# W leads the loads of a gated scan kernel; its last quarter is split where it lies and turned by two transposing transfers

### What is the reference?

```python
xn = (x - mean(x)) / sqrt(var(x) + 1e-5)            # over the last axis
z = sigmoid(einsum('btd,ed->bte', xn, Wz) + bz)
h_tilde = einsum('btd,ed->bte', xn, Wh) + bh
# h_t = (1 - z_t + 1e-8) * h_(t-1) + z_t * h_tilde_t, along t
h = scan(1 - z + 1e-8, z * h_tilde)
x_q = (xn.astype(bfloat16) / s_in).astype(float8_e4m3fn)
k_q = (kernel / s_k).astype(float8_e4m3fn)
y = bfloat16((x_q @ k_q) * (s_in * s_k)) + bias
out = x + h + y
```

### What does the change do?

The loads come in another order: the first quarter of Wz and of Wh is issued right behind tile 0 and tile 1 of x, half from SyncE and half from ScalarE, and tile 3 and the second quarter of Wh come later. Group 2 is loaded ahead of the scales and the 8-bit kernel, and group 3 behind the first transposing transfers. The last quarter of W is no longer scaled in place, turned on TensorE and split from PSUM: ScalarE scales it into a fp16 high part, VectorE writes the low part, both in the buffer `n_q[:, 1]`, and two transposing transfers put them into `w_hi` and `w_lo`, for which step 3 waits. The first `cast_q` of group 1 waits for them too. The orders of all engines up to step 3 are rewritten.

```diff
         w_turned = sem("w_turned")
+        w_part_ready = sem("w_part_ready")
+        w_low_part_ready = sem("w_low_part_ready")
+        w_part_turned = sem("w_part_turned")
         w_hi_ready = sem("w_hi_ready")
...
+        def w_part(low):
+
+            return n_q[:, 1, 2 * low:2 * low + 2].bitcast(F16)
+
         def b_of(s, tiles=slice(0, TT)):
...
                 sp.dma_start_transpose(to[:, 1, tiles].rearrange("p t k c -> p (t k) c"), flat(of[:, 1, tiles])).then_inc(turned, 16)
+
+            def turn_w_part(low, ready):
+                eb = EB - 1
+                to = (w_hi, w_lo)[low][:, :, :, eb * P:(eb + 1) * P].rearrange("p w k c -> p (w k) c")
+                sp.wait_ge(ready, 2)
+                sp.dma_start_transpose(to, flat(w_part(low))).then_inc(w_part_turned, 16)
...
             load_tile(0)
+            load_w(0, 0, 1, range(QUADS // 2))
             load_tile(1)
-            load_w(0, 0, 1, range(QUADS // 2))
+            load_w(1, 0, 1, range(QUADS // 2))
             load_tile(2)
+            load_w(0, 1, 2)
             load_tile(3)
-            load_w(0, 1, 2)
-            load_w(1, 1, 2)
             for rows, line in ((gate_rows[0:EB], bz_in), (gate_rows[EB:2 * EB], bh_in), (bias_row16[:], bias_in)):
...
                              line.rearrange("(i b e) -> b i e", i=QUADS, b=EB)).then_inc(rows_loaded, 16)
+            load_w(1, 1, 2)
             load_tile(4)
...
             load_tile(7)
+            load_group(2)
             sp.dma_start(scales[:, 0:1], s_in_in.rearrange("(a b) -> a b", a=1).to_broadcast([P, 1])).then_inc(scales_loaded, 16)
...
             sp.dma_start(kern[:], kern_in.rearrange("(k p) e -> p k e", p=P)).then_inc(kern_loaded, 16)
-            load_group(2)
             for s in range(STEPS):
...
                 if s == 1:
+                    turn_w_part(0, w_part_ready)
+                    turn_w_part(1, w_low_part_ready)
                     turn_first(x_hi, n_hi, n_hi_ready, 2, 0, first_hi_turned)
...
                     turn_first(x_lo, n_lo, n_lo_ready, 2, 1, first_lo_turned)
+                    load_group(X_SLOTS)
                 if s % EB == 1 and 2 <= s // EB + 1 < G:
...
                         load_again(g)
-                if s % EB == 0 and s // EB + 3 < G:
+                if s % EB == 0 and X_SLOTS < s // EB + 3 < G:
                     load_group(s // EB + 3)
...
             tile(1)
-            scales_of(2)
             scale_w(1, 0)
-            normalise(2)
+            tile(2)
             tile(3)
...
             scale_w(1, 2)
+            scales_of(6, 2)
+            gate(0)
+            normalise(6)
+            normalise(7)
             second_low_part(4)
-            scales_of(6, 2)
-            scale_w(0, 3)
-            gate(0)
-            scale_w(1, 3)
-            normalise(6)
+            second_low_part(5)
             gate(1)
-            second_low_part(5)
+            gate(2)
             scales_of(8, 2)
-            normalise(7)
             normalise(8)
             normalise(9)
-            gate(2)
             for s in range(EB - 1, LAST):
...
         def _(act):
-            for w, quad in ((0, 2), (0, 3), (1, 0), (1, 1), (1, 2), (1, 3)):
-                act.dma_start(wnat[quad_parts(quad), 0, w], w_rows(w, quad)[:, 0]).then_inc(w_loaded[w][0], 16)
-
+            def load_w(w):
+                for quad in range(QUADS // 2, QUADS):
+                    act.dma_start(wnat[quad_parts(quad), 0, w], w_rows(w, quad)[:, 0]).then_inc(w_loaded[w][0], 16)
+
+            load_w(0)
+            load_w(1)
             act.wait_ge(consts_ready, 3)
...
                 act.wait_ge(w_loaded[w][min(eb, 2)], QUADS * 16)
-                nc.scalar.activation(n_q[:, w, eb], wnat[:, eb, w], ACT.Abs,
+                nc.scalar.activation(n_bf[:, BF_SLOTS - 1 - w - 2 * (eb % 2)], wnat[:, eb, w], ACT.Abs,
                                      accum_out=row_sum[:, w, eb:eb + 1]).then_inc(row_sums_ready, 1)
...
+            def scale_and_split_w(w):
+                eb = EB - 1
+                act.wait_ge(row_inv_ready, eb + 2)
+                nc.scalar.activation(w_part(0)[:, w], wnat[:, eb, w], ACT.Copy,
+                                     scale=row_inv[:, w, eb:eb + 1]).then_inc(w_part_ready, 1)
+
             def to_bf(t):
...
                 act.wait_ge(n_f8_ready, t + 1)
-                if i == 0 and g >= 2:
+                if i == 0 and g == 1:
+                    act.wait_ge(w_part_turned, 2 * 16)
+                elif i == 0 and g >= 2:
                     act.wait_ge(q_turned[g % 2], g // 2 * 16)
...
             sum_rows(1, 0)
+            to_bf(0)
             first_high_part(0)
-            to_bf(0)
+            split_w(0, 0)
             first_high_part(1)
-            split_w(0, 0)
+            split_w(1, 0)
+            sum_rows(0, 1)
+            sum_rows(1, 1)
             to_bf(1)
-            sum_rows(0, 1)
-            split_w(1, 0)
-            sum_rows(1, 1)
-            to_bf(2)
             first_high_part(2)
             scale_w(0, 1)
+            scale_w(1, 1)
             first_high_part(3)
-            scale_w(1, 1)
+            split_w(0, 1)
             sum_rows(0, 2)
-            split_w(0, 1)
+            split_w(1, 1)
+            sum_rows(0, 3)
             sum_rows(1, 2)
-            sum_rows(0, 3)
+            sum_rows(1, 3)
+            gate(0)
+            scale_and_split_w(0)
+            to_bf(2)
             high_part(4)
-            sum_rows(1, 3)
-            split_w(1, 1)
+            split_w(0, 2)
+            scale_and_split_w(1)
+            high_part(5)
             to_bf(3)
             to_bf(4)
-            gate(0)
-            split_w(0, 2)
+            split_w(1, 2)
+            high_part(6)
             gate(1)
-            split_w(1, 2)
+            high_part(7)
             to_bf(5)
-            high_part(5)
+            gate(2)
             to_bf(6)
-            split_w(0, 3)
-            high_part(6)
-            gate(2)
-            split_w(1, 3)
-            high_part(7)
             to_bf(7)
...
             def scale_rows(eb):
-                dve.wait_ge(row_sums_ready, 2 * eb + 2)
+
+                dve.wait_ge(row_sums_ready, (2, 4, 7, 8)[eb])
                 row_scale(eb, slice(0, 2)).then_inc(row_inv_ready, 1)
...
                 v.tensor_tensor(w_lo[:, w, :, cut], w_bank(w, eb), w_hi[:, w, :, cut], ALU.subtract).then_inc(w_lo_ready, 1)
+
+            def scale_and_split_w_lo(w):
+                eb = EB - 1
+                dve.wait_ge(w_part_ready, w + 1)
+                v.scalar_tensor_tensor(w_part(1)[:, w], wnat[:, eb, w], row_inv[:, w, eb:eb + 1],
+                                       w_part(0)[:, w], ALU.mult, ALU.subtract).then_inc(w_low_part_ready, 1)
...
             measure(1)
+            scale_first_rows(0)
             first_normalise()
-            measure(2)
-            scale_first_rows(0)
             scale_first_w()
             scale_first_rows(1)
-            measure(3)
+            measure(2)
             first_low_part(0)
             split_w_lo(0, 0)
+            measure(3)
+            split_w_lo(1, 0)
             first_low_part(1)
-            split_w_lo(1, 0)
+            scale_rows(1)
             row_unscale(0)
...
             v.tensor_copy(bias_row[:], bias_row16[:]).then_inc(bias_row_ready, 1)
-            scale_rows(1)
-            measure(4)
-            measure(5)
+            first_low_part(2)
             dve.wait_ge(cols_turned, 1)
             v.tensor_copy(cols[:], ph[:, 3, 0, 0:3 * EB]).then_inc(cols_ready, 1)
-            first_low_part(2)
-            first_low_part(3)
+            measure(4)
             dve.wait_ge(cols_ready, 1)
...
             scale_bh(1)
+            measure(5)
+            first_low_part(3)
             split_w_lo(0, 1)
+            split_w_lo(1, 1)
             scale_rows(2)
+            scale_rows(3)
             measure(6)
             measure(7)
-            split_w_lo(1, 1)
-            scale_rows(3)
+            scale_and_split_w_lo(0)
+            gate(0)
+            split_w_lo(0, 2)
+            scale_and_split_w_lo(1)
+            scan(0)
+            split_w_lo(1, 2)
+            scale_bh(2)
+            scale_bh(3)
+            measure(8)
+            gate(1)
+            low_part(6)
+            low_part(7)
+            scan(1)
+            measure(9)
+            gate(2)
             dve.wait_ge(scales_loaded, 2 * 16)
...
             chain(v.tensor_scalar(is_safe[:], s_square[:], SAFE_S_IN_SQUARED, None, ALU.is_ge))
-            split_w_lo(0, 2)
-            gate(0)
-            measure(8)
-            scan(0)
-            split_w_lo(1, 2)
-            scale_bh(2)
-            measure(9)
-            gate(1)
-            split_w_lo(0, 3)
-            scan(1)
-            low_part(6)
-            split_w_lo(1, 3)
-            scale_bh(3)
-            low_part(7)
-            gate(2)
             scan(2)
...
                 else:
```

(31 more changed lines are left out.)

### What did one profiled run look like?

How to read it: one execution, slowest core, us unless ns; L and a number is a source line. 1 busy time by engine, 2 the same in 40 slices (tenths; PEclk the granted TensorE clock), 3 DMA queues, 4 the chain that set the end, 5 groups by cost and what they waited for, 6 DMA issues and landing times.

```text
span 408.8 us, 6629 instructions
## 1 busy us (share of the span) xinstructions
PE 400.6 (98%) x1962; PEld 191.9 (47%) x1962; DVE 337.8 (83%) x510; ACT 334.5 (82%) x549; POOL 264.0 (65%) x398
## 2 busy tenths in 40 slices
PE   8999999999999999999999999999999999999993
PEld 7754444444444444444444444444444444444453
DVE  5888899998878878878888887787888889997665
ACT  4897877887787787788788799988798799998572
POOL 5685687687765666666576576576666667565354
PEclk9999999999999999999999999999999999999998
DMA  8986438849998999999799999998998999999845
GB/s 224 263 224 168 78 53 206 161 136 197 201 228 156 241 159 205 202 185 238 144 252 142 210 248 209 232 200 189 197 235 168 257 162 207 234 211 208 156 103 102
DMA packets 176372, 77.55 MB, mean 190 GB/s; under 512 B 103116, under 2 KB 167116, under 8 KB 176332
## 3 DMA queue, kind: packets, MB, share of 16 engines
q1 hardware_dynamic: 174956, 76.44, 90.7%
q10 hardware_dynamic: 1376, 0.66, 0.6%
HBM read 36.18 MB, written 16.78 MB: 130 GB/s over the span
## 4 chain that ended last, share of the span: by engine, by line
PE 92%; SPq 3%; DMA 1%; ACT 1%; DVE 1%; issue 1%; DVEq 0%
PE py L1082 14%; PE pz L1064 13%; PE pz L1065 13%; PE pz L1070 13%; PE ph L1070 13%; PE ph L1065 13%; PE ph L1064 13%; SPq L348 2%; DMA w_natural<-in_L_attn_Wh_dram 1%; SPq L344 1%; DVE h_first L938 0%; ACT n_q L597 0%; PE py L1050 0%; ACT n_bf L629 0%; ACT w_hi L602 0%
## 5 line engine op out<-in xcount | busy, mean ns | idle before, releaser
L532 POOL TENSOR_SCALAR a<-a 128x512 f32<-128x512 f32 x63 | 41.7, 662 | 88.6 <-ACT a L676 87.7
L1064 PE MATMUL ph<-x_hi,w_hi 128*128 128x512 f16 (+1 forms) x256 | 95.9, 376 | 0.0
L1064 PE MATMUL pz<-x_hi,w_hi 128*128 128x512 f16 (+1 forms) x256 | 95.8, 376 | 0.0
L1065 PE MATMUL ph<-x_hi,w_lo 128*128 128x512 f16 (+1 forms) x256 | 95.8, 376 | 0.0
L1065 PE MATMUL pz<-x_hi,w_lo 128*128 128x512 f16 (+1 forms) x256 | 95.8, 376 | 0.0
L527 POOL TENSOR_TENSOR out_sb<-out_sb,x_again 128x512 f32<-128x512 f32 x56 | 86.5, 1551 | 13.2 <-DMA x_again<-in_L_attn_x_dram 7.2
L671 ACT ACTIVATE z<-pz,cols,unscale 128x512 f32<-128x512 f32 x63 | 48.8, 775 | 47.0 <-PE pz L1070 47.0
L845 DVE TENSOR_TENSOR n_lo<-xn,n_hi 128x512 f16<-128x512 f32 x58 | 43.3, 747 | 33.2 <-ACT n_hi L611 33.2
L1070 PE MATMUL ph<-x_lo,w_hi 128*128 128x512 f16 (+1 forms) x264 | 66.1, 373 | 0.0
L1070 PE MATMUL pz<-x_lo,w_hi 128*128 128x512 f16 (+1 forms) x264 | 66.0, 373 | 0.0
L1082 PE MATMUL py<-x_q,kq 128*128 128x512 bf16 x256 | 64.1, 379 | 0.0
(11 more groups left out here) (105 smaller groups left out, 525.9 us busy)
## 6 DMA issues: line engine op xcount, KB each, us to landing
x_ring<-in_L_attn_x_dram SPq DMA_DIRECT2D x14, 1024.0 KB, 8.2
x_again<-in_L_attn_x_dram SPq DMA_DIRECT2D x56, 256.0 KB, 5.2
out_dram<-out_sb SPq DMA_DIRECT2D x56, 256.0 KB, 5.0
x_ring<-in_L_attn_x_dram SPq DMA_DIRECT2D x16, 256.0 KB, 4.9
out_dram<-x_ring SPq DMA_DIRECT2D x4, 256.0 KB, 4.1
w_natural<-in_L_attn_Wz_dram SPq DMA_DIRECT2D x4, 128.0 KB, 3.5
w_natural<-in_L_attn_Wh_dram SPq DMA_DIRECT2D x4, 128.0 KB, 3.8
kern<-in_L_ffn_kernel_dram SPq DMA_DIRECT2D x1, 512.0 KB, 4.4
```

The source lines that it names most:

```text
L1064: pe.matmul(dst, w_hi[:, w, kb, cut], x_hi[:, slot, tiles, kb], start=(kb == 0), stop=False)
L1065: pe.matmul(dst, w_lo[:, w, kb, cut], x_hi[:, slot, tiles, kb], start=False, stop=False)
```

### What were the times without the change?

| what | value |
|---|---|
| time, median of 3 (lowest to highest) | 410.67 us (410.11 to 410.79) |
| the profiled execution: its time, its span | 410.58 us, 408.8 us |
| TensorE busy in the span | 400.6 us (98%) |
| VectorE, ScalarE, GpSimd busy | 337.8, 334.5, 264.0 us |
| TensorE busy from 45 to 395 us | 350.00 of 350.00 us |
| TensorE busy from 10 to 30 us | 19.58 of 20.00 us |
| ScalarE busy from 20 to 30 us | 9.85 of 10.00 us |
| granted clock of TensorE, 0 to 395 us | 1.00 |

### Did it help?

Run time stayed within half a per cent, up by 0.27%.

The changed kernel takes 411.65 us (median of 12, 411.44 to 412.92) against 410.65 us for the kernel before (12 runs beside it, 410.11 to 411.08). The ratio is 1.0027 with a 95% interval of 1.0020 to 1.0035, so the change makes the kernel slower by about 1.0 us. The profiled execution took 412.32 us with a span of 410.5 us. That is 0.67 us above the median. Tile 1 landed later in it than in the two profiled executions of the experiments that kept its place behind W (measured at 7.42 us against 6.41 and 6.84 us), which goes the same way, but the other executions of the changed kernel left no trace.

A forecast was written before the change was run, and what follows sets the result against it. TensorE was taken to bound the kernel. Two removed turns (1.26 us) plus the start (0.7 us) less waits (0.6 us) gave about 1.4 us, from 410.67 to 409.3 us, range 408.0 to 411.3 us.

The forecast's parts named there:

- I take 0.7 us for the start: At the start, leading with W, half its bytes over SyncE's queue, ends ScalarE's idling for Wh earlier: 0.7 us gained.
- The removed turns: Before step 3, taking two turns of W's last quarter off TensorE saves 0.63 us each, 1.26 us less.
- The term for waits: At W's third quarter, before step 3, waits on scaling and on ScalarE's split take back 0.6 us.
- the first wait: TensorE, now ahead, reaches the turn of W's third quarter before its rows are scaled; part of the 0.6 us.
- The second: ScalarE's casts stand ahead of the third quarter's second split, which step 2 needs; part of the 0.6 us.
- The transposing transfers: Issued at about 22 and 25 us, taking about 4.3 us each, landing by 30 us; no wait at step 3.
- My way to the slower side: Second transposing transfer lands 2 us or more late for step 3; Wh's late second quarter stalls ScalarE another microsecond: about 412.0 us.

### Why was the prediction wrong?

The prediction was 409.3 us, faster by 1.4 us, with a range of 408.0 to 411.3 us. The kernel took 411.65 us, slower by 1.0 us and outside the range.

**The main cause of the loss is that tile 1 of x now lands behind the first loads of W, and that VectorE's in-order queue stops the whole start for it.** In the trace of the changed kernel tile 1 is measured at 7.42 us instead of 4.92 us, and the normalise of tile 0, which stands behind that measure, begins at 8.67 us instead of 5.74 us. With only the load of tile 1 put back ahead of W the kernel took 410.35 us, 1.30 us less. With only the normalise of tile 0 moved ahead of that measure it took 410.89 us. With both it took 410.30 us, barely below the first, so the load order carries nearly all of it and VectorE's order decides only what else waits for the late tile. The start therefore cost 1.35 us, and the rest of the change returned only about 0.3 us, which makes the 1.0 us.

**The step that failed first: "I take 0.7 us for the start", as a gain.** I read that ScalarE idled 0.92 us for the first quarter of Wh and that its turn began at 10.34 us, and took an earlier W to be an earlier start. The start does not hang on W alone. The first projection needs tiles 0 and 1 as well. The row sum of Wh began at 8.26 us in the profiled execution and at 7.80 us before, so W did not reliably come earlier (in two other executions with the same loads it began at 6.89 and 7.41 us). TensorE reached step 1 at 20.83 us instead of 18.17 us. In place of a gain of 0.7 us, the profiled execution lost 2.66 us there. That execution was a late one, 0.67 us above the median. Even an early W was not worth the term: in the four kernels with tile 1 back ahead the row sum of Wh began at 6.35 to 6.46 us, over 1.3 us earlier than the 7.80 us before, and step 1 began only 0.08 to 0.33 us earlier.

**Why tile 1 came late is known only in part.** From 5 to 8 us the DMA engines were full before and after the change (share 1.02 to 1.09 in both traces), although half of Wh's quarter had moved from ScalarE's queue to SyncE's. The Trainium skill, page "DMA: Bandwidth & Descriptors", section "Issuing engines are not separate DMA queues", states that transfers started by ScalarE and SyncE run on the same 16 DMA engines and interleave. The trace agrees, in that the move left the share where it was. But full engines are not all of it: from 4 to 5 us, while tile 1 was on its way, the changed kernel moved 88 GB/s, and the same kernel with tile 1 loaded first 334 GB/s.

**A cost the prediction did not have: the clock.** TensorE had nothing to do from 5.93 to 9.34 us in the profiled execution, and its granted clock stood at 0.50 from 9 to 12 us, the 1.2 GHz level. With 48 more filling matmuls ahead of the first turn, which nothing reads, the clock stayed at 1.00 and the kernel took 411.01 us, 0.64 us less, with the data just as dependent on tile 1. By the medians, then, about half of the start's loss is the late data itself and half the low clock that follows it. The Trainium skill, page "TensorE: Matmul & The Clock Gate", section "Part 1: The HAM clock gate (the "warmup" mystery)", says that an idle TensorE is throttled to 1.2 GHz and that activity releases it. The trace agrees.

**The removed turns were mis-sized.** I took 0.63 us for each of the two turns of W's last quarter from the chain of waits. Followed by more matmuls, a turn of four transposes held up TensorE for only 0.47 us before the change (24.69 to 25.16 us and 27.93 to 28.40 us). The two together are worth 0.94 us, not 1.26 us. In the timeline of the kernel before:

```profile
24.69 0.63 PE L1050 MATMUL py<-ident,w_natural 128*128 128x128 f32 x4 [0.25 <-DVE w_lo L820]
25.16 0.38 PE L1064 MATMUL pz<-x_hi,w_hi 128*128 128x512 f16 x1
...
27.93 0.63 PE L1050 MATMUL py<-ident,w_natural 128*128 128x128 f32 x4
28.40 0.38 PE L1064 MATMUL ph<-x_hi,w_hi 128*128 128x512 f16 x1
```

In the changed kernel this gain is there: from step 1 to step 3 it takes 11.90 us instead of 12.82 us, 0.92 us less. That is why the 2.66 us lost at step 1 of the profiled execution are 1.74 us at step 4.

**The term for waits was too small once the start was repaired, and half of it named the wrong engine.** I took back 0.6 us for two waits: TensorE, being ahead, would reach the turn of the third quarter of W before its rows are scaled, and ScalarE's casts would delay the split of that quarter. In the changed kernel, where TensorE came late, the first wait is absent (2.59 us from step 1 to that turn, as before). With the start repaired, wholly or in part, it came in four of five executions and cost 0.35 to 0.49 us. But it came less because TensorE was ahead (it reached step 1 at 17.84 to 18.51 us, against 18.17 us before) than because GpSimd began to scale that quarter later, at 20.17 to 20.70 us instead of 19.38 us. The second was there and larger, but not for ScalarE. With the normalise of tile 0 and the load of tile 1 both put back, the turns' places were filled by waits. Between the turn of the third quarter of Wh and step 3 TensorE spent 6.64 us, 1.0 us more than the 5.6 us with the waits removed. Adding two unused turns back in their old places lengthened this stretch by only 0.10 us, and the kernel took 410.49 us instead of 410.30 us. But it was VectorE's order that set these waits: with the two low parts of W's third quarter moved ahead of the gate and the scan of step 0, and nothing else on top of the repaired start, the kernel took 409.84 us, a ratio of 0.9977 to the kernel before (interval 0.9968 to 0.9986). The change itself had moved the first of these low parts behind the gate. In the changed kernel itself, where TensorE comes later, the stretch takes 6.28 us (26.45 to 32.73), so the late start hides a part of these waits.

**What held:** TensorE bounds the kernel and carries every early difference to the end. In all eight profiled executions the time was 374.4 to 374.6 us from the start of step 4. The transposing transfers did not hold TensorE in the changed kernel, though they were issued at 26.00 and 27.73 us and not at about 22 and 25 us: they took 3.1 and 3.3 us instead of 4.3 us, landed by 31.0 us, and step 3 began at 32.73 us. My way to the slower side was wrong in both of its parts. It blamed the second transposing transfer and the later load of Wh's second quarter, and the loss came from tile 1 ahead of both. ScalarE had no wait for the second quarter of Wh.

**What stays open:** how much of tile 1's later landing is the later issue and how much the transfers ahead of it, and why the DMA engines moved so little from 4 to 5 us. It was issued 0.91 us later and measured 2.5 us later in the profiled execution, and in three executions with W ahead of it, it was measured at 6.41, 6.84 and 7.42 us. No run parts the two. Nor was the last quarter's new path tried on the kernel before with its own orders, so what that path is worth by itself is not shown.

### What carries over to other kernels?

Before crediting an earlier load, list what it pushes back, and look in each in-order queue for independent work that stands behind the wait for the pushed-back tile. When an engine that bounds the kernel loses work, check which value it needs next and which engine's order delivers that: here the order of two instructions on VectorE decided whether the kernel with its start repaired was 0.3 or 0.9 us below the kernel before. Price a pipelined TensorE group by the distance between successive starts, not by the length of its piece in the chain of waits.

### What did the runs show that I had not expected?

A gap of 3.4 us on TensorE ahead of its first useful work had a second cost behind it. The granted clock fell to 0.50 for about 3 us, and the way from the first turn to the first projection took 4.06 us instead of 2.79 us with the same orders at a clock of 1.00. Filling the gap with matmuls that nothing reads returned 0.64 us of a 411.65 us kernel. The landing of one tile of 256 KB varied by 1.0 us between executions whose loads were issued in the same order, which is as much as the whole change of the time (1.0 us). The start of step 4 tracked each profiled time to within 0.2 us.
